# Weight requests moved from SyncE to ScalarE, and a new order of every engine's work, in a four-layer transformer kernel

## The diff under test

ScalarE issues the layers' weights in place of SyncE. For the first layer it does so before its loop; for the next layers each load stands in its list of calls behind a wait for the last use of its place. The up projection's weights come in two halves with a signal each. Every engine's list of calls is written anew; on TensorE, VectorE, ScalarE and SyncE the unit numbers are shifted by one against the iteration. Old lists are cut where the kernel above has them.

```diff
-W_in = signals(nc, "w", {}, dict(qk=2, v=1, qc=1, up=4, o=1, oc=1))
+W_in = signals(nc, "w", {}, dict(qk=2, v=1, qc=1, up0=2, up1=2, o=1, oc=1))
...
-    def next_layer(n):
-        L, i = divmod(n, NB)
-        u = n - i - 1
-        if not 1 <= L <= 2:
-            return
-        if i == 0:
-            e.wait_ge(*S["Q_qp"].at(u))
-            e.wait_ge(*S["Q_kp"].at(u))
-            load_split(L + 1, "qk", 0, (0, 1))
-        if i == 1:
-            e.wait_ge(*S["V_vp"].at(u))
-            load_split(L + 1, "v", 0, (2,))
-        if i == 2:
-            e.wait_ge(*S["K_qp"].at(u))
-            load_split(L + 1, "qc", 3, (0,))
-        if i == 2:
-            e.wait_ge(*S["T_op"].at(u))
-            load_own(L + 1, "o")
-        if i == 4:
-            e.wait_ge(*S["B_op"].at(u))
-            load_own(L + 1, "oc")
-        if i == 4:
-            e.wait_ge(*S["C_hp"].at(u))
-            load_split(L + 1, "up", 4, range(4))
+    for n in range(0, N_ITER):
         p, q, m, a, b, c, d = n, n - 1, n - 2, n - 3, n - 4, n - 5, n - 6
...
+        recips_out(n - 5, rcat_b, r_b, S["B_rh"], S["B_rl"], S["B_rb"], S["B_rec"])
+        max_out(n - 3, mT_a, 1, q_cat[(n - 3) % 2], S["A_ml"], S["A_mrow"])
+        cross_key_rows_low(n - 4)
+        cross_query_rows_high(n - 4)
+        cross_query_rows_low(n - 4)
+        key_rows_high(n - 2)
+        key_rows_low(n - 2)
+        query_rows_high(n - 2)
+        query_rows_low(n - 2)
+        max_out(b, mT_b, 0, qc_cat, S["K_mh"], S["K_mrow"])
+        load_self_gate(a)
+        max_out(b, mT_b, 1, qc_cat, S["K_ml"], S["K_mrow"])
+        sums_out(a, s_a, u_a, S["A_ue"], S["A_rc"], S["A_sum"])
+        load_residual(a)
+        load_x(n - 1)
         load_mlp_gate(n - 5)
...
+        pack(a, u_a, S["A_sum"], S["A_pack"])
+        recips_out(a, rcat_a, r_a, S["A_rh"], S["A_rl"], S["A_rb"], S["A_rec"])
+        load_mlp_bias(c)
         store(d)
...
+        sums_out(b, s_b, u_b, S["B_ue"], S["B_rc"], S["B_sum"])
+        load_context(n - 2)
+        pack(b, u_b, S["B_sum"], S["B_pack"])
+        cross_key_rows_high(a)
+        max_out(m, mT_a, 0, q_cat[m % 2], S["A_mh"], S["A_mrow"])
...
+    for n in range(0, N_ITER):
         q, a, c, d = n - 1, n - 3, n - 5, n - 6
         if live(n) and n % NB == 0:
             e.wait_ge(s_w[layer(n)], 16 * n_w[layer(n)])
+        context_rstd(n - 2)
+        cross_residual(a)
+        self_residual(n - 2)
+        mlp_sum(n - 5)
         self_rstd(n)
+        mlp_residual(n - 4)
         self_sum(n - 2)
...
         cross_rstd(n - 2)
...
         mlp_rstd(n - 3)
...
         if n == 0:
...
-    for n in range(N_ITER):
+    def load_split(L, name, tile, first, pieces):
+        for i in pieces:
+            e.dma_start(W[tile][:, i, :, :, :].rearrange("p a c n -> p (a c n)").bitcast(F32),
+                        split[L][first + i, :, :]).then_inc(W_in[name].sem, 16)
+    def load_own(L, k):
+        dst, src, signal = own_load(L, k)
+        e.dma_start(dst, src).then_inc(signal.sem, 16)
+    def last_of_layer(u):
+        return live(u) and live(u + 1) and (u + 1) % NB == 0
+    def next_queries_keys(q):
+        if last_of_layer(q):
+            e.wait_ge(*S["Q_qp"].at(q))
+            e.wait_ge(*S["Q_kp"].at(q))
+            load_split(layer(q) + 1, "qk", "qkv", 0, (0, 1))
+    def next_values(m):
+        if last_of_layer(m):
+            e.wait_ge(*S["V_vp"].at(m))
+            load_split(layer(m) + 1, "v", "qkv", 0, (2,))
+    def next_cross_queries(a):
+        if last_of_layer(a):
+            e.wait_ge(*S["K_qp"].at(a))
+            load_split(layer(a) + 1, "qc", "qc", 3, (0,))
+    def next_self_out(a):
+        if last_of_layer(a):
+            e.wait_ge(*S["T_op"].at(a))
+            load_own(layer(a) + 1, "o")
+    def next_cross_out(b):
+        if last_of_layer(b):
+            e.wait_ge(*S["B_op"].at(b))
+            load_own(layer(b) + 1, "oc")
+    def next_up_low(c):
+        if last_of_layer(c):
+            e.wait_ge(*S["C_hp"].at(c, 2))
+            load_split(layer(c) + 1, "up0", "up", 4, (0, 1))
+    def next_up_high(c):
+        if last_of_layer(c):
+            e.wait_ge(*S["C_hp"].at(c))
+            load_split(layer(c) + 1, "up1", "up", 4, (2, 3))
+    def next_rest(n):
+        if 6 <= n < 11:
+            for dst, src in layer_loads(2)[n - 6::5]:
+                e.dma_start(dst, src).then_inc(s_w[2], 16)
+        if n == NB + 7:
+            for used in ("C_down", "V_vs", "K_res", "K_ql", "K_kl", "K_vs", "Q_ql", "Q_kl", "C_h"):
+                e.wait_ge(*S[used].at(NB - 1))
+        if NB + 7 <= n < NB + 13:
+            for dst, src in layer_loads(3)[n - NB - 7::6]:
+                e.dma_start(dst, src).then_inc(s_w[3], 16)
+    load_split(1, "qk", "qkv", 0, (0, 1))
+    load_split(1, "v", "qkv", 0, (2,))
+    load_split(1, "qc", "qc", 3, (0,))
+    load_split(1, "up0", "up", 4, (0, 1))
+    load_split(1, "up1", "up", 4, (2, 3))
+    for n in range(0, N_ITER):
         q, m, a, b, c = n - 1, n - 2, n - 3, n - 4, n - 5
         if live(n) and n % NB == 0:
             e.wait_ge(s_w[layer(n)], 16 * n_w[layer(n)])
-        keys_high(q)
-        self_weights(n - 2, 0)
-        self_weights(n - 2, 1)
-        self_weights(n - 2, 2)
-        self_weights(n - 2, 3)
-        self_weights(n - 2, 4)
-        self_weights(n - 2, 5)
-        self_weights(n - 2, 6)
-        self_weights(n - 2, 7)
-        cross_max_high(n - 3)
-        self_heads(n - 2, 0)
-        self_heads(n - 2, 1)
-        cross_weights(n - 3, 0)
-        mlp_modulated(n - 4)
-        cross_weights(n - 3, 1)
-        cross_weights(n - 3, 2)
-        cross_heads(n - 3, 0)
-        cross_weights(n - 3, 3)
-        gelu_table(n - 4)
-        mlp_act(n - 4, 0)
-        mlp_act(n - 4, 1)
-        cross_heads(n - 3, 1)
-        context_out(n - 2)
-        mlp_act(n - 4, 2)
-        cross_keys_high(n - 2)
-        self_modulated(n)
-        self_max_high(n - 1)
-        cross_x_out(n - 2)
-        mlp_act(n - 4, 3)
-        cross_queries_high(n - 2)
-        exp_table(n - 4)
-        queries_high(n)
+        cross_x_out(n - 4)
+        mlp_act(n - 6, 3)
+        cross_queries_high(n - 4)
+        keys_high(n - 2)
+        exp_table(n - 6)
+        next_self_out(n - 4)
+        next_rest(n)
+        next_up_low(n - 6)
+        self_weights(a, 0)
+        self_weights(a, 1)
+        queries_high(n - 2)
+        self_weights(a, 2)
+        self_weights(a, 3)
+        next_up_high(n - 6)
+        self_weights(a, 4)
+        self_weights(a, 5)
+        self_weights(a, 6)
+        self_weights(a, 7)
+        next_queries_keys(n - 2)
+        cross_max_high(b)
+        next_cross_queries(n - 4)
+        self_heads(a, 0)
+        self_heads(a, 1)
+        next_cross_out(n - 5)
+        cross_weights(b, 0)
+        mlp_modulated(c)
+        cross_weights(b, 1)
+        cross_weights(b, 2)
+        cross_weights(b, 3)
+        cross_heads(b, 0)
+        gelu_table(c)
+        mlp_act(c, 0)
+        mlp_act(c, 1)
+        cross_heads(b, 1)
+        next_values(m)
+        context_out(a)
+        mlp_act(c, 2)
+        cross_keys_high(a)
+        self_modulated(q)
+        self_max_high(m)
...
+    for n in range(0, N_ITER):
         p, q, m, a, b, c, d = n, n - 1, n - 2, n - 3, n - 4, n - 5, n - 6
         if live(n) and n % NB == 0:
             e.wait_ge(s_w[layer(n)], 16 * n_w[layer(n)])
-        mlp_x_high(n - 4)
-        mlp_x_low(n - 4)
-        values_out(n - 1)
-        self_max(n - 1, 4)
-        self_stats(n)
-        self_heads_normed(n - 2)
-        self_max(n - 1, 5)
-        self_normed(n)
-        self_gated(n - 2)
-        self_max(n - 1, 6)
-        cross_stats(n - 2)
-        self_max(n - 1, 7)
-        cross_normed(n - 2)
-        cross_keys_low(n - 2)
-        cross_values_out(n - 2)
-        self_max_low(n - 1)
-        self_x_high(n)
-        cross_x_low(n - 2)
-        cross_recips(n - 3)
-        self_x_low(n)
-        context_stats(n - 1)
-        cross_queries_low(n - 2)
-        queries_low(n)
-        keys_low(n)
-        cross_heads_normed(n - 3)
-        cross_sum(n - 3)
-        mlp_stats(n - 3)
-        cross_max(n - 2, 0, 0)
-        cross_max(n - 2, 0, 1)
-        cross_max(n - 2, 1, 0)
-        cross_max(n - 2, 1, 1)
-        cross_max(n - 2, 2, 0)
-        cross_max(n - 2, 2, 1)
-        cross_max(n - 2, 3, 0)
-        cross_max(n - 2, 3, 1)
-        mlp_normed(n - 3)
-        cross_max_low(n - 2)
-        self_max(n, 0)
-        context_normed(n - 1)
-        self_max(n, 1)
-        self_max(n, 2)
-        mlp_gated(n - 4)
-        self_max(n, 3)
-        self_recips(n - 1)
-        if n == 0:
-            e.wait_ge(s_sel, 5)
-            e.tensor_copy(sel[:, :, :].rearrange("s c m -> s (c m)"), p_f[0][0:64, 0:2 * P]).then_inc(s_sel, 1)
+        self_x_low(n - 2)
+        context_stats(a)
+        cross_queries_low(n - 4)
+        keys_low(n - 2)
+        cross_heads_normed(n - 5)
+        queries_low(n - 2)
+        cross_sum(n - 5)
```

(209 more changed lines are left out.)

## The computation

```python
mod = jax.nn.silu(t_emb) @ adaln_w + adaln_b
sh_sa, sc_sa, g_sa, sh_ff, sc_ff, g_ff = jnp.split(mod[:, None, :], 6, axis=-1)
xm = _ln(x) * (1.0 + sc_sa) + sh_sa
qkv = (xm @ qkv_w + qkv_b).reshape(B, N, 3, H, HD)      # N = 256, H = 16, HD = 16
...
x = x + g_sa * (_attend(q, k, v) @ sa_proj_w + sa_proj_b)
q = _heads(_ln(x) @ q_w + q_b)
kv = (context @ kv_w + kv_b).reshape(B, S, 2, H, HD)    # S = 77
...
x = x + _attend(q, k, v) @ ca_proj_w + ca_proj_b
xm = _ln(x) * (1.0 + sc_ff) + sh_ff
h = jax.nn.gelu(xm @ fc1_w + fc1_b, approximate=True)   # 1024 wide
x = x + g_ff * (h @ fc2_w + fc2_b)
```

## The kernel as it stood

| | before |
|---|---|
| time, median of 3 (lowest to highest) | 3065.11 us (3057.47 to 3068.83) |
| profiled execution | 3066.34 us, span 3064.5 us |
| PE busy | 2780.9 us (91%) |
| DVE busy | 1782.1 us (58%) |
| ACT busy | 1541.6 us (50%) |
| POOL busy | 681.4 us (22%) |
| mean granted TensorE clock | 0.965 of full speed |
| chain that ended last, largest shares | PE 44%, SP queue 12% (L1229: 10%), issue 7%, DVE 6%, DMA 6% |

### One profiled run, no edit

The page is one execution under the profiler, slowest core; times in us unless marked ns, Lnnn a source line. Parts: engine busy times, 40 slices in busy tenths (PEclk is TensorE's granted clock), DMA queues, the critical chain, the costliest instruction groups (busy, mean ns, idle before and its releaser), DMA issues.

```text
span 3064.5 us, 61863 instructions
## 1 busy us (share of the span) xinstructions
PE 2780.9 (91%) x23508; PEld 2311.7 (75%) x23508; DVE 1782.1 (58%) x3583; ACT 1541.6 (50%) x2701; POOL 681.4 (22%) x760
## 2 busy tenths in 40 slices
PE   5999999975898999998989999999888999999997
PEld 4999999973676777777767777777776777777776
DVE  1344444433576776776757666666665666666652
ACT  2444444422454555555555555555555555555653
POOL 3343343330121221221212112122121111111111
PEclk7999999996799999999999999999999999999998
DMA  5122111003434344345353443434435345344331
GB/s 162 62 74 86 66 65 39 26 25 101 96 74 128 83 97 111 85 96 127 82 133 76 112 105 84 124 81 99 117 92 133 79 106 109 79 105 109 81 77 40
DMA packets 276262, 277.90 MB, mean 91 GB/s; under 512 B 90176, under 2 KB 205232, under 8 KB 275968
## 3 DMA queue, kind: packets, MB, share of 16 engines
q1 hardware_dynamic: 272736, 268.82, 35.9%
q10 hardware_dynamic: 3232, 5.12, 0.5%
HBM read 99.03 MB, written 29.56 MB: 42 GB/s over the span
## 4 chain that ended last, share of the span: by engine, by line
PE 44%; SPq 12%; issue 7%; DVE 6%; DMA 6%; ACT 1%; POOL 0%; POOLq 0%; ACTq 0%; DVEq 0%
SPq L1229 10%; PE gbank L2206 8%; PE obank L2052 6%; PE gbank L2052 6%; DMA q_cat<-q_hl 5%; PE obank L2059 5%; PE obank L2137 4%; PE score L2103 4%; PE score L2117 2%; DVE r_a L1779 2%; PE obank L2183 2%; PE obank L2283 1%; PE obank L2279 1%; PE gbank L2090 1%; DVE y_c L1948 1%
## 5 line engine op out<-in xcount | busy, mean ns | idle before, releaser
L1594 ACT ACTIVATE p_f<-score 128x1024 f32<-128x1024 f32 (+1 forms) x576 | 562.8, 1023 | 373.1 <-PE score L2117 264.3
L1796 DVE TENSOR_REDUCE m_a<-score 128x4 f32<-128x1024 f32 x384 | 462.4, 1218 | 116.7 <-PE score L2103 116.7
L2206 PE MATMUL gbank<-w,h_c 128*128 128x256 f32 x1536 | 390.4, 393 | 1.3 <-ACT h_c L1611 0.9
L2206 PEld LDWEIGHTS gbank<-w,h_c 128*128 128x128 f32 x1536 | 281.3, 193 | 49.5 <-issue 1.6
L959 PE MATMUL m_ps<-m_comb,m_w 128*128 128x256 f32 x2304 | 300.4, 286 | 0.0
L959 PEld LDWEIGHTS m_ps<-m_comb,m_w 128*128 128x128 f32 x2304 | 284.7, 190 | 3.1 <-issue 1.7
L2103 PE MATMUL score<-k_cat,q_cat 48*128 48x256 f32 x1536 | 163.5, 313 | 64.7 <-DMA q_cat<-q_hl 60.5
L2137 PE MATMUL obank<-p_f,v_s 128*20 128x256 f32 x3072 | 210.3, 406 | 0.0
L2052 PE MATMUL gbank<-xT_c,w_up 128*128 128x256 f32 x1152 | 164.4, 293 | 50.3 <-DVE v_s L1937 47.5
L632 ACT ACTIVATE m_hf<-m_ps,tab 128x256 f32<-128x256 f32 x192 | 80.5, 470 | 252.6 <-PE m_ps L959 252.6
L1547 POOL TENSOR_TENSOR y_c<-y_c,res_c 128x512 f32<-128x512 f32 x48 | 61.5, 1281 | 643.9 <-DVE y_c L1948 643.9
(11 more groups left out here) (234 smaller groups left out, 5582.2 us busy)
## 6 DMA issues: line engine op xcount, KB each, us to landing
q_cat<-q_hl SPq DMA_DIRECT2D x288, 128.0 KB, 3.7
k_cat<-k_hl SPq DMA_DIRECT2D x288, 128.0 KB, 4.1
qc_cat<-qc_hl SPq DMA_DIRECT2D x288, 128.0 KB, 3.2
split_L<-m_cut SPq DMA_DIRECT2D x24, 512.0 KB, 5.2
x_a<-x_after_L SPq DMA_DIRECT2D x48, 256.0 KB, 2.8
res_a<-x_after_L SPq DMA_DIRECT2D x48, 256.0 KB, 4.0
kc_cat<-kc_hl SPq DMA_DIRECT2D x288, 39.0 KB, 1.9
x_after_L<-y_c SPq DMA_DIRECT2D x32, 256.0 KB, 4.0
```

Of the source, the lines that this page charges most:

```text
L1594: e.activation(p_f[i % 4][0:n, :], score[i % 2].ap[0:n, :, :].rearrange("p h n -> p (h n)"), ACT.Exp, scale=SCALE).then_inc(ex.sem, 1)
L1796: e.tensor_reduce(m_a[:, :, i::NPAIR].rearrange("p t h -> p h t"), score[i % 2].ap[:, :, :].rearrange("p h (t k) -> p h t k", t=TT), AX.X, ...
L2206: mm = e.matmul(B_DOWN.ap[:, tt, :], h_c[:, k, tt * P:(tt + 1) * P], weights_of(d)["w2"][:, k, :], start=(k == 0), stop=(k == MC - 1))
```

## On the chip

Change in run time: -2.2%.

| | before | after |
|---|---|---|
| time, median of 4 | 3066.97 us (3057.47 to 3070.41) | 2996.62 us (2995.09 to 2997.99) |
| profiled execution's span | 3064.5 us | 2996.2 us |
| PE busy | 2780.9 us (91%) | 2816.4 us (94%) |
| mean granted TensorE clock | 0.965 | 0.962 |

The ratio is 0.9775 (95% interval 0.9752 to 0.9799): 70 us, 2.25%, faster.

A forecast was written before the change was run, and what follows sets the result against it. TensorE, working 91% of the span, was taken to bound the blocks, so only closed gaps count: 3065 - 17 - 26 - 7 = 3015, plus 5 us for small new waits, gives 3020 us, range 2975 to 3062.

The forecast's parts named there:

- The change of layer: TensorE's two waits of 9.4 us at layer changes, for cross projection weights SyncE requests late; ScalarE asks earlier: 17 us off.
- v_s ahead of the low part: VectorE writes v_s before xT_c's low part, cutting TensorE's wait before the first up projection: 0.6 us x 44 = 26 us.
- The start: Waits for q_cat between 680 and 800 us, 18.9 us, where SyncE also issues the first layer's weights: 7 us off.
- The steady part of the q_cat wait: TensorE's q_cat waits outside the start, 41.6 us, end an equally long row of SyncE issues in both orders: no gain.
- TensorE's wait for ScalarE's x_a stays: 40.6 us of waits remain, as the order around x_a, cross keys then x_a on ScalarE, is the same.
- The way to slower, VectorE held behind its first statistics: First norm directly behind its statistics on VectorE could delay score maxima by 1.22 us in 46 iterations: 56 us, about 3076.

## Looking back

### Why the prediction was right, and where it was too cautious

The main cause of the 70 us is that two sets of TensorE's waits went. First, its 47.5 us of waits for VectorE's v_s ahead of the up projection are gone: with only the old order of v_s and xT_c's low part put back into the changed kernel, 35.9 us of them returned and the time rose by 42 us, from 2996.6 to 3039.0. Second, the weights left SyncE's list: with that part alone the kernel before went from 3064.6 to 3036.7 us, 28 us (95% interval 19 to 40), as 18.8 us of waits at the changes of layer and 37.5 us of waits for q_cat went. That 42 and 28 add up to just 70 is partly luck. They come from two different kernels, and the new lists also cost something, as told at the end of this section.

- *The change of layer (taken as 17 us).* Right in the mechanism, a little too large. TensorE had waited twice 9.4 us because SyncE asked for the cross projection's weights too late. Those waits are gone with the whole change and with the weights alone. The two iterations in question, measured between the starts of TensorE's transpositions of x_a, went from 58.2 and 57.5 us to 49.5 and 51.2, 15 us together, and to 50.7 and 53.7 with the weights alone, 11 us.
- *v_s ahead of the low part (taken as 26 us).* The right step, but the sum left terms out. It counted 0.6 us an iteration, by which v_s moves up in VectorE's list, while an iteration's wait was 1.08 us and all of it went. The move itself was sized well: with GpSimd's old order back in the changed kernel, v_s was ready 0.55 us earlier than before (median, counted from the last values matmuls). TensorE's new list, which the sum put at nothing here, comes to the up projection 0.37 us later, as it has more other matmuls in between. Together they left 7.5 us of the 47.5, and the time stayed at 2997.7. VectorE's order without TensorE's new list was not run. What the prediction did not see at all is why v_s was late before. VectorE's two small writes of r_a took 1.19 and 1.22 us beside three GpSimd additions in a row, 0.18 and 0.19 when these stood elsewhere. Moving GpSimd's additions alone, with the old lists of VectorE and TensorE, took the kernel from 3064.6 to 3011.8 us and ended the waits for v_s. The two ways do not add up, since they close the same gap.
- *The start (taken as 7 us).* Right: the waits for q_cat between 680 and 800 us fell from 18.9 to 11.2 us.
- *"The steady part of the q_cat wait, 60.5 - 18.9 = 41.6 us, ends a row of SyncE issues of the same length in both orders" and so stays.* This step failed: only 15.4 - 11.2 = 4.2 us were left. The wait was not steady. With the weights alone moved to ScalarE, and SyncE's order otherwise old, the q_cat waits fell from 60.5 to 23.0 us, so most of them came from weight requests among SyncE's row copies; from 2540 to 2900 us, where the kernel before requests no weights, they were 2.7 us in all. Fourteen waits that ended within 11 us after such a request held 33.8 of the 41.6 us. A rival reason, that the gate and residual loads right behind the query rows slowed these, did not hold: with the loads put back there the time was 3000.2 us and the waits for q_cat 15.5.
- *TensorE's wait for ScalarE's x_a stays.* Right: 40.6 us before, 43.3 after.
- *The way to slower, VectorE held behind its first statistics (56 us).* VectorE did stand idle there, 1.23 us in one steady iteration, but TensorE's waits for the row maxima m_a ahead of its plain scores were 5.0 us after against 4.0 before, so no such cost followed.

Two items went the other way and kept the time above what the closed gaps promise. The waits for qc_cat rose from 1.8 to 13.6 us, and to 14.1 with the weights alone. And the new lists give away some of the gain: the kernel before with only the weights on ScalarE and GpSimd's order took 2984.6 us, ratio 0.9729 (0.9710 to 0.9748) against 0.9775 (0.9752 to 0.9799) for the whole change. TensorE's busy time differs too, 2777.1 to 2780.9 us in the four profiles with its old list and 2816.4 to 2819.5 in the four with the new one, but it does not account for the loss. From the start of the fifth unit to that of the last it is 25 us longer in the changed kernel than in the kernel with the two parts, and the stretch itself 3.3 us longer. The rest of the 15.6 us between these two profiled spans lies ahead of the first unit (4.4 us), in the first four (3.3) and from the start of the last one on (4.6). Why is open, and which of the moved calls matters was not tried.

### What to carry to other kernels

When a short VectorE instruction takes as long as a GpSimd one, put the two timelines side by side; moving GpSimd's work was worth 53 us of 3065 here, and new lists on VectorE and TensorE closed 40 of the same 47.5 us of waits without it. A wait that is averaged over iterations may belong to a few: look at where it falls before calling it steady. Room that is read from one iteration may be missing in half of them. After a rewrite of many lists, put single parts on the old kernel: two parts of this one did better than all of it.

### What the runs showed of the hardware

**VectorE and GpSimd block each other.** VectorE's 128x32 cast and subtraction of r_a took 0.18 and 0.19 us alone, and 1.19 and 1.22 beside GpSimd additions of 1.28 to 1.30 us. The 128x512 subtraction for xT_c's low part took 0.69 us alone and a median 1.65 beside such an addition. In the kernel before, one steady iteration has both writes of r_a end 0.04 to 0.05 us after the addition beside them. It goes both ways: GpSimd's addition to y_c took a median 1.28 us in the kernel before and up to 1.74 in the changed one. The write of v_s, which reads one operand from PSUM and one from SBUF, overlapped a GpSimd addition in 45 of 48 units of the changed kernel and stayed at 0.68 to 0.69 us. The Trainium skill, SBUF — State Buffer, section "Who interferes with whom", says that a VectorE instruction with two SBUF inputs contends with a GpSimd one that reads SBUF, that a cast can run in a 2-port mode and contends there, that the one which comes second is blocked for the other's whole instruction, and that one SBUF input outside these modes does not contend. The trace agrees for the subtraction, the blocking and v_s; for the cast it shows the contention, and no run shows in which mode it ran.

**A second issuing queue is not a second set of transfers.** The loads that ScalarE issues run beside SyncE's row copies. DMA issues of the changed kernel between 1045 and 1075 us (KB each, median us from issue to landing):

```profile
w<-in_L_xcond_fc_w_dram ACTq DMA_DIRECT2D x1, 1024.0 KB, 9.1
qc_cat<-qc_hl SPq DMA_DIRECT2D x6, 128.0 KB, 6.9
```

Over the whole run the qc_cat copies land after 3.2 us. The Trainium skill, DMA: Bandwidth & Descriptors, section "Issuing engines are not separate DMA queues", says that transfers of all issuers interleave on the same 16 engines and that a second issuer saves issue time only; it calls that time usually small. The trace agrees on the first: the copies landed later beside the load. The second no run here decides. The move was worth 28 us, but it also made requests earlier and took them out of the row copies' queue, and issue time was not measured apart.

**The granted clock fell at such a wait.** Stretches of the changed kernel (us; busy us of PE, PEld, DVE, ACT, POOL; granted clock; DMA share; GB/s). TensorE idled 3.19 us for qc_cat until 1058.82:

```profile
1050.00:1055.00 5.00, 5.00 (x29) 3.81 (x28) 2.02 (x5) 3.92 (x6) 0.00 (x0) 1.00 0.88 257
1055.00:1058.00 3.00, 0.63 (x8) 0.42 (x8) 0.83 (x4) 0.00 (x0) 1.93 (x5) 0.94 1.09 238
1058.00:1061.00 3.00, 2.18 (x20) 1.46 (x24) 0.86 (x2) 0.00 (x0) 0.88 (x1) 0.50 1.06 221
...
1066.00:1071.00 5.00, 5.00 (x21) 3.84 (x21) 2.42 (x6) 1.43 (x2) 0.00 (x0) 0.50 0.00 0
1071.00:1076.00 5.00, 5.00 (x37) 3.14 (x39) 1.99 (x5) 0.85 (x2) 0.00 (x0) 0.63 0.11 33
1076.00:1081.00 5.00, 5.00 (x49) 3.64 (x38) 4.11 (x5) 1.62 (x2) 0.00 (x0) 1.00 0.26 74
```

The clock was at full speed (2.4 GHz) before the idle stretch and at half (1.2 GHz) behind it, until between 1071 and 1076 us. This iteration took 55.3 us, the shortest ones 44.5, so the wait of 3.2 us is the smaller part of the 10.8 us that were lost there. No run shows how much of the rest the half clock cost.
